# Attention and a routed two-layer expert stage: 32 expert tiles of 256 rows and seven of 128 in place of 39 of 256, and the first gathers moved up

### What is the reference?

```python
# x, ctx_1024: (16, 256, 256) float32; 16 heads of 16; E = 8 experts, H = 1024, TOP_K = 2
x = x + tanh(g_xattn) * cross_attention(layernorm(x), ctx_1024)
xt = layernorm(x).reshape(4096, 256)
logits = xt @ Wr + br
top_vals, top_idx = top_k(logits, 2)
gate = softmax(where(in_top_2, logits, -inf))
h = relu(einsum('td,edh->teh', xt, W1) + b1)
y = einsum('teh,ehd->ted', h, W2) + b2
x = x + tanh(g_ffn) * einsum('ted,te->td', y, gate)
```

### What does the change do?

The tiles are 32 of 256 rows, then seven of 128. Each expert's whole 256-row tiles come first; VectorE then orders the experts' leftovers (over 128 rows ahead of up to 128) and gives each a 256-row tile as long as any of the 32 is left, and 128-row tiles after that. The table's operations are spread over steps 3 to 5 and the fillers' first part moves from the end of step 5 to the end of step 6, its second part to the end of step 7; eight steps are unrolled ahead of the loop (six before), and the last ten or so after it. In a small tile each transfer, product and result is of 128 rows; the number of first-product matmuls stays. In the last attention body the gathers of tiles 0 and 1 stand before and after the normalization, and the list scatters 3 to 5 follow them without pacing.

```diff
     SUB = 2
     TS = SUB * P
-    NT = (2 * T + E * (TS - 1)) // TS
-    NS = NT * SUB
+    BIGS, SMALLS = 2 * T // TS, E - 1
+    NT = BIGS + SMALLS
+    NS = BIGS * SUB + SMALLS
     KR = NTERM * DH
     BIG = 3.0e38
     PAIR = 2 * C
     LISTED = E * T + 8 * TS
     EARLY_PAIRS = 5
     EARLY = -(-(EARLY_PAIRS * PAIR * P * 2 - E * (TS - 1)) // TS)
-    LATER = NT - EARLY
-    assert (2 * T - EARLY * TS + E * (TS - 1)) // TS <= LATER
+    LATER = BIGS - EARLY
     IDLE_AT = LISTED // P
...
-        LEAD, PEELED, TILE_LEAD = 4, 6, 6
+        LEAD, PEELED, TILE_LEAD = 4, 6, 8
...
-            laps = (NT - 1) // 2 - 1
+            laps = BIGS // 2 - 1
...
+        def subs(j):
+
+            return SUB if not isinstance(j, int) or j < BIGS else 1
+
+        def slot_at(j):
+
+            return SUB * j if not isinstance(j, int) or j <= BIGS else SUB * BIGS + j - BIGS
+
+        def subs_to(lap):
+
+            return SUB * lap if not isinstance(lap, int) or lap <= BIGS // 2 else SUB * BIGS // 2 + lap - BIGS // 2
...
-            for j in range(EARLY, NT):
+            for j in range(EARLY, BIGS):
                 slot_load(j)
-
-            hold(sp, y_sent[0], 16 * SUB * ((NT + 1) // 2))
-            hold(sp, y_sent[1], 16 * SUB * (NT // 2))
+            hold(sp, table_ready, 6)
+            for j in range(BIGS, NT):
+                slot_load(j)
+
+            hold(sp, y_sent[0], 16 * subs_to((NT + 1) // 2))
+            hold(sp, y_sent[1], 16 * subs_to(NT // 2))
...
+            def gather(j, lap, par):
+                hold(pool, slots_full[par], 16 * (lap + 1))
+                wait(pool, xg_full[par], 16 * subs_to(lap))
+                nc.gpsimd.tensor_copy(gather_idx[par][:, 0:subs(j)].unsqueeze(2), slots[:, ds(slot_at(j), subs(j)), 0:1]).then_inc(idx_ready, 1)
+                hold(pool, idx_ready, j + 1)
+                wait(pool, gT_done, j - 1)
+                rows = xn2_d[0:EARLY_PAIRS * 2 * L, :] if isinstance(j, int) and j < EARLY else xn2_d
+                for s in range(subs(j)):
+                    nc.gpsimd.indirect_dma_start(xg[par][:, s, :], None, rows,
+                                                 bass.IndirectOffsetOnAxis(gather_idx[par][:, s:s + 1], 0)).then_inc(xg_full[par], 16)
...
-                    done = min(v, 2) if isinstance(m, int) and m == NB else v
-                    hold(pool, exp_done, 8 * (m - 1) + done + 1)
+                    hold(pool, exp_done, 8 * (m - 1) + v + 1)
...
+                last = isinstance(m, int) and m == NB
+                if last:
+                    hold(pool, av_mm, 8 * (NB - 1))
+                    hold(pool, xn2_stored, 16 * EARLY_PAIRS * 2)
+                    gather(0, 0, 0)
+                elif sending and par == 0:
                     paced(3, 3)
                 if post:
                     norm2(m - 2)
-                if sending and par == 0:
+                if last:
+                    gather(1, 0, 1)
+                    for n in range(3, 6):
+                        send_entry(t - 3, n)
+                elif sending and par == 0:
                     paced(4, 5)
                     paced(5, 7)
...
             def scatter(j, par, s, lap):
-                hold(pool, y_ready, SUB * j + s + 1)
+                hold(pool, y_ready, slot_at(j) + s + 1)
                 if s == 0:
                     hold(pool, dest_ready, j + 1)
                     if isinstance(j, int) and j == 0:
                         hold(pool, x1_stored, 16 * NB)
-                    wait(pool, y_sent[1 - par], 16 * SUB * (lap + par))
+                    wait(pool, y_sent[1 - par], 16 * subs_to(lap + par))
                 else:
-                    hold(pool, y_sent[par], 16 * (SUB * lap + 1))
+                    hold(pool, y_sent[par], 16 * (subs_to(lap) + 1))
                 nc.gpsimd.indirect_dma_start(out_rows, bass.IndirectOffsetOnAxis(dest_idx[par][:, s:s + 1], 0),
                                              yb[par][:, s, :], None, compute_op=ALU.add).then_inc(y_sent[par], 16)
 
-            hold(pool, av_mm, 8 * (NB - 1))
-            hold(pool, xn2_stored, 16 * EARLY_PAIRS * 2)
-            gather(0, 0, 0)
-            gather(1, 0, 1)
             residual(NB - 1)
             tokens(NB // 2 - 2)
             gather(2, 1, 0)
@@ -730,7 +757,7 @@
             def step(j, t, i):
                 if there(j, 2) and not (isinstance(j, int) and j < 2):
                     gather(j + 2, t + 1, i)
-                if there(j, -2):
+                if there(j, -2) and subs(j - 2 if isinstance(j, int) else j) == SUB:
                     scatter(j - 2, i, 1, t - 1)
                 if there(j, -1):
                     scatter(j - 1, 1 - i, 0, t + (i - 1) // 2)
...
+            def share_out():
                 dve.wait_ge(counted, 2)
                 mark(nc.vector.tensor_scalar(many[:], e_cnt[:], float(P), None, ALU.is_ge))
-                link(nc.vector.tensor_tensor(e_cnt[:], e_cnt[:], done_e[:], ALU.subtract))
-                tile_counts(float(TS - 1))
-                link(nc.vector.tensor_tensor(coef[:], coef[:], done_e[:], ALU.subtract))
-                link(nc.vector.tensor_tensor(coef[:, 0:E - 1], coef[:, 0:E - 1], done_e[:, 1:E], ALU.add))
+                tile_counts(0.0)
+                mark(nc.vector.tensor_copy(whole[:], e_tiles[:]))
+                mark(nc.vector.tensor_scalar(big_left[:], t_end[:, E - 1:E], -1.0, float(BIGS), ALU.mult, ALU.add))
+                link(nc.vector.scalar_tensor_tensor(out=rest[:], in0=e_tiles[:], scalar=-float(TS), in1=e_cnt[:], op0=ALU.mult, op1=ALU.add))
+                mark(nc.vector.tensor_scalar(over_half[:], rest[:], float(P + 1), None, ALU.is_ge))
+                link(nc.vector.tensor_scalar(over_none[:], rest[:], 1.0, None, ALU.is_ge))
+                link(nc.vector.tensor_tensor(rest[:], over_none[:], over_half[:], ALU.subtract))
+                prefix(order, rest)
+                prefix(order_half, over_half)
+                link(nc.vector.scalar_tensor_tensor(out=order[:], in0=order[:], scalar=order_half[:, E - 1:E], in1=rest[:], op0=ALU.add, op1=ALU.mult))
+                link(nc.vector.tensor_tensor(order_half[:], order_half[:], over_half[:], ALU.mult))
+                link(nc.vector.tensor_tensor(order[:], order[:], order_half[:], ALU.add))
+                link(nc.vector.scalar_tensor_tensor(out=extra[:], in0=order[:], scalar=big_left[:], in1=over_none[:], op0=ALU.is_le, op1=ALU.mult))
+
+            def later_table():
+                link(nc.vector.tensor_tensor(e_tiles[:], whole[:], extra[:], ALU.add))
+                link(nc.vector.scalar_tensor_tensor(out=e_tiles[:], in0=done_e[:], scalar=-1.0 / TS, in1=e_tiles[:], op0=ALU.mult, op1=ALU.add))
+                prefix(t_end, e_tiles)
+                link(nc.vector.tensor_scalar(coef[:], e_tiles[:], -float(TS), float(T), ALU.mult, ALU.add))
+                next_region(done_e)
                 tile_table(EARLY, LATER)
-                link(nc.vector.tensor_scalar(tb_sum[:], tb_sum[:], done_e[:, 0:1], None, ALU.add))
-                nc.vector.scalar_tensor_tensor(out=tile_base[:, EARLY:NT], in0=tile_no[0:1, 0:LATER], scalar=float(TS), in1=tb_sum[0:1, :],
-                                               op0=ALU.mult, op1=ALU.add).then_inc(table_ready, 1)
-
-            def fillers():
+                table_bases(EARLY, LATER, TS, done_e)
...
+            def small_table():
+                mark(nc.vector.tensor_tensor(over_none[:], over_none[:], extra[:], ALU.subtract))
+                mark(nc.vector.tensor_scalar(whole[:], whole[:], float(TS), None, ALU.mult))
+                settle()
+                link(nc.vector.scalar_tensor_tensor(out=e_tiles[:], in0=over_half[:], scalar=1.0, in1=over_none[:], op0=ALU.add, op1=ALU.mult))
+                prefix(t_end, e_tiles)
+                link(nc.vector.tensor_scalar(coef[:], e_tiles[:], -float(P), float(T), ALU.mult, ALU.add))
+                next_region(whole)
+                tile_table(BIGS, SMALLS)
+                table_bases(BIGS, SMALLS, P, whole)
+
+            def passed_rows():
...
+                if there(j, -1) and subs(j - 1 if fixed else j) == SUB:
                     result(j - 1, t + (i - 1) // 2, 1 - i, 1, e)
                 if fixed and j == 2:
                     gate_share()
                     gate_first(q)
                     gate_second()
                 if fixed and j == 3:
+                    share_out()
+                if fixed and j == 4:
                     later_table()
+                if fixed and j == 5:
+                    small_table()
                 if there(j, 1):
                     for half in range(2):
                         cut_hidden(j + 1, 1 - i, half)
                 if fixed and j == 0:
                     router(NB - 1, 1, 7)
                     listed_top(q)
+                elif fixed and j == TILE_LEAD - 2:
+                    passed_rows()
                 elif fixed and j == TILE_LEAD - 1:
```

(87 more changed lines are left out.)

### Where does the old version spend its time?

One profiled execution on the slowest core, in us unless ns is written; L12 is line 12 of the kernel. 1 busy time (PEld: TensorE's weight loads), 2 busy tenths in 40 slices (PEclk: granted clock), 3 DMA queues, 4 the chain that ended last, 5 costly groups with the idle time before them and its releaser, 6 DMA issues.

```text
span 912.0 us, 22725 instructions
## 1 busy us (share of the span) xinstructions
PE 775.5 (85%) x6728; PEld 523.9 (57%) x6729; DVE 631.8 (69%) x1270; ACT 415.5 (46%) x784; POOL 450.1 (49%) x453
## 2 busy tenths in 40 slices
PE   4479988888889888754698769999999999999993
PEld 2235555444545555323576457777777777777771
DVE  5568899989997999861557346666666666666663
ACT  2066777766767676661333213333333333333330
POOL 5113334646555554354555625555544455555532
PEclk9699999999999999985899889999999999999998
DMA  4435565566666666542213223323332222232322
GB/s 130 118 106 157 166 198 165 143 165 167 173 173 173 173 173 165 143 130 46 82 28 45 38 24 47 48 45 48 50 50 48 46 46 46 46 52 43 50 34 29
DMA packets 98524, 86.87 MB, mean 95 GB/s; under 512 B 22822, under 2 KB 87532, under 8 KB 98348
## 3 DMA queue, kind: packets, MB, share of 16 engines
q1 hardware_dynamic: 81164, 65.73, 25.8%
q0 software_dynamic: 17024, 20.53, 14.6%
q10 hardware_dynamic: 288, 0.00, 0.0%
HBM read 54.53 MB, written 31.54 MB: 94 GB/s over the span
## 4 chain that ended last, share of the span: by engine, by line
PE 41%; DMA 18%; DVE 16%; issue 13%; POOL 6%; ACT 3%; SPq 2%; POOLq 1%; DVEq 0%; ACTq 0%
PE banks L1680 12%; DMA out_dram<-yb,dest_idx 12%; DVE negmax L1053 5%; PE banks L1666 4%; PE banks L1668 4%; PE banks L1667 4%; PE banks L1583 3%; PE banks L1502 3%; DMA xg<-xn_rows,gather_idx 2%; PE banks L1479 2%; PE banks L1571 2%; DVE stats L977 2%; ACT probs L855 1%; POOL token_lists L650 1%; DMA xres<-in_x 1%
## 5 line engine op out<-in xcount | busy, mean ns | idle before, releaser
L926 ACT ACTIVATE hid<-banks,b_col 128x256 f32<-128x256 f32 x312 | 130.5, 470 | 244.0 <-PE banks L1668 127.2
L1680 PE MATMUL banks<-wall,hh 128*128 x624 | 225.3, 383 | 1.7 <-DVE yb L1426 1.7
L714 POOL DMA_INDIRECT out_dram<-yb,dest_idx x78 | 133.4, 1711 | 169.2 <-issue 67.2
L1666 PE MATMUL banks<-xh,wall 128*128 128x256 f16 x624 | 173.5, 278 | 7.9 <-DVE xl L1364 5.4
L1053 DVE TENSOR_REDUCE negmax<-banks 128x4 f32<-128x1024 f32 x128 | 155.8, 1217 | 26.6 <-PE banks L1550 25.9
L1668 PE MATMUL banks<-xh,wall 128*128 128x256 f16 x624 | 173.5, 278 | 0.0
L1667 PE MATMUL banks<-xl,wall 128*128 128x256 f16 x624 | 173.4, 278 | 0.0
L855 ACT ACTIVATE probs<-banks 128x1024 f32<-128x1024 f32 x128 | 131.1, 1024 | 79.9 <-PE banks L1571 77.9
L1680 PE MATMUL banks<-wall,hl 128*128 x624 | 158.9, 275 | 0.0
L702 POOL DMA_INDIRECT xg<-xn_rows,gather_idx x78 | 88.5, 1135 | 46.0 <-issue 22.9
L1583 PE MATMUL banks<-probs,vaug 128*32 128x256 f32 x1024 | 83.6, 398 | 27.1 <-ACT probs L855 16.9
(11 more groups left out here) (184 smaller groups left out, 1192.8 us busy)
## 6 DMA issues: line engine op xcount, KB each, us to landing
wst<-in_L_ffn_W SPq DMA_DIRECT2D x30, 512.0 KB, 4.8
k_parts<-kparts SPq DMA_DIRECT2D x48, 128.0 KB
ks<-k_parts SPq DMA_DIRECT2D x64, 96.0 KB, 2.2
q_parts<-qparts SPq DMA_DIRECT2D x48, 128.0 KB, 2.0
qs<-q_parts SPq DMA_DIRECT2D x64, 96.0 KB, 2.2
xin<-in_x SPq DMA_DIRECT2D x16, 256.0 KB, 5.1
cin<-in_ctx SPq DMA_DIRECT2D x16, 256.0 KB, 5.4
xres<-in_x SPq DMA_DIRECT2D x16, 256.0 KB, 4.3
```

The source lines that it names most:

```text
L714: nc.gpsimd.indirect_dma_start(out_rows, bass.IndirectOffsetOnAxis(dest_idx[par][:, s:s + 1], 0), yb[par][:, s, :], None, compute_op=ALU.a ...
L926: ins = nc.scalar.activation(hid[half][:, c % (HC // 2), :], banks[:, b, c % 2 * TS:(c % 2 + 1) * TS], ACT.Relu, bias=b1_col[:, ds(e * HC ...
L1666: nc.tensor.matmul(dst, hi, xh[par][:, m, :], start=(m == 0), stop=False)
L1680: ins = nc.tensor.matmul(dst, h_[:, c, s * P:(s + 1) * P], w_, start=(c == 0 and k == 0), stop=(c == HC - 1 and k == 1))
```

### How long did it take before?

| | us |
|---|---|
| median of 3 | 920.37 (916.33 to 920.69) |
| the profiled execution | 913.82 |
| its span | 912.0 |
| PE busy | 775.5 (85%) |
| DVE busy | 631.8 (69%) |
| POOL busy | 450.1 (49%) |
| ACT busy | 415.5 (46%) |

### What happened to the run time?

Run time went down by 4.0%.

The changed kernel takes 883.62 us (median of 4, 878.3 to 887.12) against 919.23 us before (916.33 to 920.69): a ratio of 0.9602, with a 95% interval of 0.9564 to 0.964. That is 36.6 us less (0.0398 x 919.23). The two profiled executions took 913.82 and 884.82 us, so their traces explain 29 us. The rest is spread between executions: the profiled one before was faster than every timed one (916.33 at least).

What follows compares the result with a forecast made beforehand. The expert stage was taken as bound by TensorE, 10.87 us between tiles' transposes; 920.4 us less 17 (small tiles, net), 9 (first gather) and 6 (fillers) gave 888 us, between 873 and 903.

Steps and rivals of the forecast that it cites:

- the small tiles' net gain: Expert stage, seven half-size tiles: 31 us saved less 14 us returning as waits, a net gain of 17 us.
- what they save: Seven small tiles in the expert stage: each 4.4 us less than the 10.87 us of a full tile, 31 us together.
- what comes back as waits: Small steps of the expert stage: waits for VectorE's low part and for gathered rows, together 14 us.
- 6.4 us of TensorE work for a small tile: Expert stage: first product taken at 3.4 us, second product about 2.7 us, for a small tile of 6.4 us.
- 101 ns: Time per matmul of 8 columns with float32 weights; were float16 loads that slow, the first product would stay at 4.8 us.
- waits for VectorE's low part: Small steps: VectorE makes the result ahead of the next tile's low part, about 2.5 us in four steps.
- waits for gathered rows: Small steps: result, scatter issue, gather and landing take about 7 us, mostly hidden by a half step; three times 1.3 us.
- the strongest other way: Half steps near 11 us each, delayed norm takes the gather's gain, tables stall TensorE some 5 us: 925 us; no separate chance.
- The first gathers: Ahead of the tiles: the gather moves ahead of 4 us of normalizing and four sends, gaining 9 of 12.3 us.
- the 12.3 us: TensorE's wait for the first gather ahead of the tiles; 9 us counted as gain, since norm and lists come later.
- The fillers: TensorE waits 7.0 us for the list's fillers; standing two steps after the tables, they save 6 us of it.
- VectorE's longer tables: Expert stage: claimed to mostly fit VectorE's idle third, with no term in the sum; the other way had some 5 us.

### Why was the prediction right, and which of its terms were off?

**The outcome.** 888 us were forecast, between 873 and 903, and 883.62 measured; a gain of 32 us was forecast, and 36.6 came. The cause is three separate gains. Alone on the kernel before, the earlier gathers measured 12.9 us (ratio 0.986), the later fillers 11.4 us (0.9876), and the tiles alone, with the other two undone, 16.4 us (0.9822). The three parts were the right ones. That the small tiles' net gain came out close was luck in part: what they save and what comes back as waits were both put too low, and the two errors nearly cancel.

**The small tiles: what they save.** The prediction took 6.4 us of TensorE work for a small tile, as it feared that loading weights would keep the first product's matmuls at up to 101 ns. They come 0.055 us apart at full clock, each with a weight load of its own. The timeline of PE after:

```profile
830.24 0.22 PE L1742 MATMUL banks<-xh,wall 128*128 128x128 f16 x1
830.30 0.22 PE L1743 MATMUL banks<-xl,wall 128*128 128x128 f16 x1
```

A group of six such matmuls and two of the second product takes 0.66 us (830.99 to 831.65), eight of them 5.3 us, and with 0.27 us of transposes a small tile is 5.6 us. So 7 x (10.87 - 5.6) = 37 us were to be had, where the prediction had 31.

Against 55 ns the Trainium skill has two figures: "TensorE: Matmul & The Clock Gate", section "Back-to-back issue gap", states about 81 ns for a sustained stream of loads and matmuls of 128 columns, and N/2.4 + 2.5 ns, 56 ns, for the isolated gap. This trace, a stream with a load for each matmul, agrees with the second; by the first a small tile would be an estimated 1.2 us longer (48 x 26 ns).

A second gain was not in the sum: a shorter end. Behind the last matmul the kernel before took 14.0 us (897.98 to 912.0), the changed one 6.9 (876.19 to 883.1), 7.1 us less. Before, two scatters start behind the last matmul, each only when the one ahead of it has landed; after, it is one, and it starts as soon as its result is ready. The timelines of POOL, before and then after:

```profile
902.14 1.54 POOL L714 DMA_INDIRECT out_dram<-yb,dest_idx  x1 [3.03 <-DMA out_dram<-yb,dest_idx]
906.61 1.55 POOL L714 DMA_INDIRECT out_dram<-yb,dest_idx  x1 [2.93 <-DMA out_dram<-yb,dest_idx]
```

```profile
878.64 1.54 POOL L745 DMA_INDIRECT out_dram<-yb,dest_idx  x1 [3.28 <-DVE yb L1495]
```

**What came back: 28 us, not 14.** From the transposes of tile 32 to the last matmul it is 93.3 us before and 84.8 after. So only 8.5 us of the 37 are left there, and with the 7.1 us of the end they make the 15.6 us that the trace shows; the prediction had 17. The prediction's 14 us were waits for VectorE's low part, put at four of 2.5 us, and waits for gathered rows, put at three of 1.3 us. The first were four of 2.27 us. The second were four, 2.25 + 0.62 + 1.41 + 2.58 = 6.9 us, where before there was one of 0.95. Two waits of the last second products for VectorE's result make 4.1 us, where before there was one of 1.7. Together that is 17.4 us more waiting than before. The rest was not in the sum at all: half clock. By stretch (length, busy us and instructions of PE, PEld, DVE, ACT and POOL, granted clock, DMA share, GB/s), first the whole stretch before, then those stretches after in which the granted clock was below 1.00:

```profile
804.70:898.30 93.60, 90.94 (x683) 66.88 (x681) 60.77 (x114) 29.32 (x67) 45.19 (x36) 1.00 0.29 41
```

```profile
817.60:821.60 4.00, 4.00 (x26) 2.90 (x26) 0.00 (x0) 1.17 (x4) 0.36 (x1) 0.57 0.30 33
...
823.90:829.90 6.00, 5.27 (x40) 3.55 (x40) 2.01 (x4) 1.25 (x4) 3.13 (x3) 0.72 0.31 46
...
834.70:841.20 6.50, 5.08 (x40) 3.61 (x40) 1.95 (x4) 1.25 (x4) 3.21 (x3) 0.74 0.28 43
...
846.00:852.30 6.30, 3.73 (x40) 2.62 (x40) 1.99 (x4) 1.25 (x4) 3.12 (x3) 0.96 0.30 42
852.30:856.10 3.80, 3.77 (x26) 2.73 (x26) 0.00 (x0) 1.20 (x4) 0.00 (x0) 0.62 0.02 4
858.40:865.50 7.10, 7.10 (x64) 5.13 (x64) 1.99 (x4) 2.02 (x7) 1.60 (x1) 0.76 0.17 18
867.60:871.80 4.20, 4.15 (x16) 1.86 (x16) 1.96 (x4) 0.00 (x0) 1.56 (x1) 0.65 0.29 31
```

The length of each stretch times what its clock lacks of 1.00 adds up to about 10 us, an estimate. With the waits that is 27.4 of the 28.4 us.

Behind the wait that ended at 834.74 us, for instance, TensorE is at 1.2 GHz for part of the stretch and at 2.4 GHz for the rest: the matmuls come 0.11 us apart up to 837.9 us and 0.055 from 838.3 on. The Trainium skill, in "TensorE: Matmul & The Clock Gate", section "HAM oscillation — how this bites in real kernels", tells of waits within a loop that bring half clock with every lap. The small steps here show it in most laps, not in all: three of the four waits of 2.27 us had it behind them (0.72, 0.74 and 0.76 in the mean), the one that ended at 845.97 us hardly (0.96).

**What set the small step.** The prediction's sum treated two waits side by side, one for VectorE's order and one for the gather, and named the loop of gather, scatter and VectorE, near 11 us a step, as the strongest other way. Between the transposes of tiles 35 to 38 that other way came true: 12.4, 11.3 and 11.1 us. The chain after shows one turn of it:

```profile
832.62 0.23 DVE dest_f L1489
...
833.07 1.84 issue
835.12 1.99 POOL out_dram L745
...
837.58 3.60 DMA xg<-xn_rows,gather_idx
841.23 0.44 PE banks L1728 x2
```

The first 1.2 us of that "issue" are VectorE's three result operations (832.99 to 834.26 in its timeline). A small tile's only result is ready when its step ends; GpSimd scatters it, and only then starts the next gather, whose rows land 8.6 us after the step's end (832.62 to 841.23), in the middle of the next step. The prediction had put this way at about 7 us. With the 2.65 us from one tile's transposes to the end of its step (829.97 to 832.62) it makes the 11.3 us. With VectorE's low part moved ahead of the result, the kernel took 885.91 us, no less: the 2.27 us waits were gone, but there were waits of 1.2 to 1.7 us for the result and longer ones for the rows. With the gathers of tiles 35 to 38 moved ahead of one scatter, it took 872.58 us, and the distance fell to 8.3 to 9.9 us. With both it took 869.44 us, 7.4 to 8.0 us a step at full clock. The first small steps were faster from the start (9.1, 8.1 and 8.9 us); they follow results of full tiles.

**The first gathers: 9 us forecast, 10.8 in the trace.** The prediction let some of the 12.3 us return as a later norm and later list scatters. Less came back than that: a wait of 1.2 us for the rows was left. With this part alone the stretch was 8.8 us shorter.

**The fillers: 6 us forecast, 10.6 in the trace.** The fillers say where the padding rows of a list go in the output; VectorE's comparisons for them held TensorE for 7.0 us between the transposes of tiles 7 and 8. The prediction counted this wait and no more. Behind it lay 1.7 us of issue and matmuls at half clock, 0.21 us apart for 256 columns, 1.5 us more, and all of it went. In the run of the kernel before with the fillers moved alone the same stretch fell from 23.2 to 12.6 us.

**VectorE's longer tables.** The prediction let them "mostly fit its idle third". With the tiles alone they did from tile 8 on (tiles 8 to 32 took 264.6 us, before 265.1), but with the fillers in their old place behind them tile 7 to tile 8 took 25.8 us, not 23.2. In the changed kernel tiles 8 to 32 took 3.7 us longer than before, 2.4 of them between tiles 9 and 11, where the later fillers stand and a wait of 1.4 us for rows has come. The fillers moved alone cost 1.3 us there, so the two together cost more than either. The remaining 1.3 us are within what the traces differ by among themselves (tiles 12 to 32 took 220.7 to 222.9 us in all eight).

### What carries over to other kernels?

Before halving a tile, follow one turn of its slowest loop across the engines: here result, scatter, gather and landing took 8.6 us and half a step came on top, so a step that fell to 5.6 us of matmuls still took 11. Where one queue serves both the end of a tile and the start of a later one, put the start first: that took 12.3 us off the changed kernel. The old order had cost little while the tiles were large; from tile 8 on TensorE waited for rows five times, 1.3 us at most. A wait of TensorE is worth its length and, most times here, the half-clock matmuls behind it. A wait for work at the end of another engine's queue can go by moving that work one step, not by making it smaller: here 10.6 us went for a wait of 7.0 us.

### What did the runs show of the hardware that was not expected?

Float16 matmuls of 128 x 128 weights and 128 columns come 55 ns apart at full clock, with a new weight load each, and about 107 ns apart at half clock; the 101 ns of the float32 case is no guide to them.

A wait of 2.27 us did not always bring half clock. With the early gathers alone, the stretch behind the one that ended at 819.59 us ran at a granted clock of 1.00, and those behind the waits of 827.85 and 837.59 us at 0.67 and 0.68. By stretch:

```profile
819.50:823.20 3.70, 3.60 (x40) 2.80 (x41) 2.00 (x4) 1.25 (x4) 1.59 (x2) 1.00 0.40 65
...
827.80:833.00 5.20, 5.15 (x41) 3.74 (x42) 2.07 (x4) 1.25 (x4) 3.19 (x3) 0.67 0.35 48
...
837.50:842.80 5.30, 5.20 (x40) 3.96 (x41) 2.11 (x4) 1.25 (x4) 1.72 (x1) 0.68 0.21 25
```

The 40 matmuls of such a stretch took 3.6 us in the first case and 5.2 us in the others, so this alone is worth 1.6 us. What decides it stays open.
